# Rotary products of an inner attention added by TensorE while it turns them, and part of a layer norm moved from ScalarE to GpSimd

**Trace summary.** One profiled execution on the slowest core, in us unless ns is written; L12 is line 12 of the kernel. 1 busy time (PEld: TensorE's weight loads), 2 busy tenths in 40 slices (PEclk: granted clock), 3 DMA queues, 4 the chain that ended last, 5 costly groups with the idle time before them and its releaser, 6 DMA issues.

```text
span 1958.1 us, 30884 instructions; the slowest of 8 cores (1946.4 to 1958.1 us)
## 1 busy us (share of the span) xinstructions
PE 1762.0 (90%) x10880; PEld 833.3 (43%) x10880; DVE 945.3 (48%) x1689; ACT 857.6 (44%) x1477; POOL 862.0 (44%) x944
## 2 busy tenths in 40 slices
PE   2799999967678888999999999778889999999997
PEld 1345555533334444444444444334443444444443
DVE  0367777745688882222212212688882222123333
ACT  1478888855568782222011101468782222022211
POOL 2667777757998861111000014898861111012101
PEclk8899999988899998999999999899998999999999
DMA  9845554573485656652034351475656752036612
GB/s 174 203 84 103 103 107 100 100 157 82 88 131 112 124 104 124 126 104 55 1 56 77 57 88 28 81 131 111 127 105 118 128 104 54 22 68 148 145 57 94
DMA packets 329652, 195.01 MB, mean 100 GB/s; under 512 B 285996, under 2 KB 294700, under 8 KB 329312
## 3 DMA queue, kind: packets, MB, share of 16 engines
q0 software_dynamic: 33888, 93.12, 26.8%
q1 hardware_dynamic: 295616, 99.92, 24.9%
HBM read 172.32 MB, written 20.97 MB: 99 GB/s over the span
## 4 chain that ended last, share of the span: by engine, by line
PE 68%; POOL 11%; DVE 9%; DMA 6%; issue 3%; ACT 3%; SPq 0%; POOLq 0%; ACTq 0%; DVEq 0%
PE pX L1038 10%; PE pJ L821 7%; PE pJ L1038 6%; PE pJ L937 5%; PE pJ L1018 4%; PE pJ L1019 4%; PE pX L1019 4%; PE pX L1018 4%; PE pS L1019 4%; PE tbf L1019 4%; PE tr L1018 4%; PE pS L1018 4%; DMA o_pt<-o_p 3%; DVE cols L1343 2%; DMA wkT_bf<-wkT 2%
## 5 line engine op out<-in xcount | busy, mean ns | idle before, releaser
L561 POOL DMA_DIRECT2D w1bf<-w1p x112 | 62.8, 561 | 534.7 <-PE pX L1019 324.9
L937 PE MATMUL pJ<-i_wqkv,i_xT 128*128 128x512 bf16 x768 | 194.1, 398 | 40.4 <-DVE i_xT L1394 13.8
L1038 PE MATMUL pX<-w2bf,geglu 128*128 128x512 bf16 x880 | 201.2, 382 | 0.0
L1483 DVE SCALAR_TENSOR_TENSOR geglu<-pX,b1a_sb,gelu 128x512 bf16<-128x512 f32 x88 | 62.0, 746 | 241.6 <-PE pX L1019 241.6
L1226 ACT ACTIVATE gelu<-pJ,b1g_sb 128x512 f32<-128x512 f32 x88 | 55.7, 684 | 266.5 <-PE pJ L1019 266.5
L1226 ACT ACTIVATE gelu<-pS,b1g_sb 128x512 f32<-128x512 f32 (+1 forms) x88 | 55.6, 683 | 240.7 <-PE pS L1019 218.1
L1018 PE MATMUL pJ<-ln2T,w1bf 128*128 128x512 bf16 x352 | 134.5, 382 | 4.4 <-DVE x_sb L1416 2.3
L1019 PE MATMUL pJ<-ln2T,w1bf 128*128 128x512 bf16 x352 | 134.4, 382 | 0.0
L1018 PE MATMUL pX<-ln2T,w1bf 128*128 128x512 bf16 x352 | 133.4, 379 | 0.0
L1019 PE MATMUL pX<-ln2T,w1bf 128*128 128x512 bf16 x352 | 133.4, 379 | 0.0
L1038 PEld LDWEIGHTS pX<-w2bf,geglu 128*128 128x128 bf16 x880 | 83.7, 98 | 115.2 <-issue 25.5
(11 more groups left out here) (185 smaller groups left out, 3858.9 us busy)
## 6 DMA issues: line engine op xcount, KB each, us to landing
w1bf<-w1p POOLq DMA_DIRECT2D x76, 512.0 KB, 5.2
w2bf<-w POOLq DMA_DIRECT2D x42, 256.0 KB, 6.1
x_scratch<-x_sb POOLq DMA_DIRECT2D x16, 512.0 KB, 3.4
x1b<-x_scratch SPq DMA_DIRECT2D x16, 512.0 KB, 5.1
out<-x_sb SPq DMA_DIRECT2D x15, 512.0 KB, 3.4
h2B<-x_sb SPq DMA_DIRECT2D x32, 224.0 KB, 2.6
x_sb<-x POOLq DMA_DIRECT2D x1, 4096.0 KB, 83.6
i_rot<-rotpk SPq DMA_DIRECT2D x32, 128.0 KB, 2.5
```

Of the source, the lines that this page charges most:

```text
L561: pool.dma_start(FB[l].w1[n % 4][:, a * k:z * k], dram[f"w1p{l}"][ht][:, a * k:z * k]).then_inc(D_w1[n % 4], 16)
L937: last = pe.matmul(ps[:], B.xT[e % 2][:, x:x + 128], B.wqkv[:, o:o + INNER], start=(j == 0), stop=(j == 7))
L1038: last = pe.matmul(ps[:, 0:512], B.gg[0:kw, (ii * NHT + kk) * 128:(ii * NHT + kk) * 128 + 128], B.w2[0:kw, kk * D + n * 512:kk * D + n * 5 ...
L1483: dve.scalar_tensor_tensor(out, HB[ht % 2][v + half][0:ow, :].rearrange("p (t k) -> p t k", t=4), b1a[l][0:ow, ht:ht + 1], B.gl[half][0:ow ...
```

**Timings so far.**

| | before |
|---|---|
| median of 3 runs (lowest to highest) | 1965.87 us (1961.34 to 2138.82) |
| the profiled execution's own time | 1959.65 us |
| span of the profiled (slowest) core | 1958.1 us |
| spans of all 8 cores | 1946.4 to 1958.1 us |
| TensorE busy | 1762.0 us (90%) |
| VectorE busy | 945.3 us (48%) |
| ScalarE busy | 857.6 us (44%) |
| GpSimd busy | 862.0 us (44%) |
| mean granted TensorE clock by core | 0.967 to 0.974 |

**Reference program.**

```python
# DIM = 1024, DIM_HEAD = 64, HEADS = 8, INNER = 512, WINDOW = 512, DEPTH = 2
        def shift_token(t):
            t1, t2 = jnp.split(t, 2, axis=-1)
            t2 = jnp.pad(t2, ((0, 0), (1, 0), (0, 0)))[:, :-1]
            return jnp.concatenate([t1, t2], axis=-1)

        def l2norm(t):
            return t / jnp.clip(jnp.linalg.norm(t, axis=-1, keepdims=True), 1e-12)

        def rotary_xpos(q, k):
            n = q.shape[-2]
            half_idx = jnp.arange(0, DIM_HEAD, 2, dtype=jnp.float32)
            inv_freq = 1.0 / 10000.0 ** (half_idx / DIM_HEAD)
            t = jnp.arange(n, dtype=jnp.float32)
            freqs = t[:, None] * inv_freq[None, :]
            freqs = jnp.concatenate([freqs, freqs], axis=-1)
            base = (half_idx + 0.4 * DIM_HEAD) / (1.4 * DIM_HEAD)
            power = (t - n // 2) / float(WINDOW // 2)
            scale = base[None, :] ** power[:, None]
            scale = jnp.concatenate([scale, scale], axis=-1)
            cos, sin = (jnp.cos(freqs), jnp.sin(freqs))
            q = q * cos * scale + rotate_half(q) * sin * scale
            k = k * cos / scale + rotate_half(k) * sin / scale
            return (q, k)

        # local_attention: softmax over the last 512 keys, per head
    def _layer(x, wqkv, qs, ksc, wo, lg, lb, w1, b1, w2, b2):
            b, n, _ = x.shape
            h = shift_token(x)
            qkv = h @ wqkv
            q, k, v = jnp.split(qkv, 3, axis=-1)
            to_heads = lambda t: t.reshape(b, n, HEADS, DIM_HEAD).transpose(0, 2, 1, 3)
            q, k, v = (to_heads(q), to_heads(k), to_heads(v))
            q = l2norm(q) * qs
            k = l2norm(k) * ksc
            q, k = rotary_xpos(q, k)
            o = local_attention(q, k, v)
            o = o.transpose(0, 2, 1, 3).reshape(b, n, INNER)
            x = x + o @ wo
            h = shift_token(x)
            mu = h.mean(-1, keepdims=True)
            var = h.var(-1, keepdims=True)
            h = (h - mu) / jnp.sqrt(var + 1e-05) * lg + lb
            h = h @ w1 + b1
            a, g = jnp.split(h, 2, axis=-1)
            h = a * jax.nn.gelu(g, approximate=False)
            x = x + h @ w2 + b2
            return x
        for l in range(DEPTH):
            x = _layer(x, wqkv[l], q_scale[l], k_scale[l], wo[l], lg[l], lb[l], w1[l], b1[l], w2[l], b2[l])
```

**Patch.**

- GpSimd now works in the other order: it clamps the sums (a 128x8 operation that VectorE did), takes the power, multiplies the projection by it into an fp32 tile, and writes the two table products as two bf16 tiles h1 and h2. The fp32 addition is gone. It starts a row of k or q in step 3 or 6, after VectorE's sums, where the products had started in steps 2 and 4.
- TensorE adds the two tiles while it turns them: for each of the four blocks two matmuls against the identity accumulate into an fp32 PSUM bank, where one transpose into a bf16 view had been. VectorE evicts the turned tile from fp32. The turn of oT stays as it was.
- The turn of qT, and its eviction, move from step 1 to step 2. The sequence of the users of the banks pJ stays the same.
- The normalized rows of the first eight tiles of each layer (two operations of 128x512 each) are written by GpSimd in step 5, right after the root, and no longer by ScalarE in step 7. ScalarE still writes those of the other tiles.

```diff
-            t=[at(f"t{i}", INNER, F32, t + 2048 * i) for i in range(2)],
-            h=[at(f"h{k}", INNER, BF16, h + 1024 * i) for i, k in enumerate("kq")],
+            t=at("t", INNER, F32, t),
+            h=[[at(f"h{k}{n}", INNER, BF16, o + 1024 * n) for n in range(2)] for k, o in (("k", h), ("q", t + 2048))],
...
-    ITURNS = {1: ("qT", 1), 3: ("oT", -1), 7: ("kT", 2)}
+    ITURNS = {2: ("qT", 1), 3: ("oT", -1), 7: ("kT", 2)}
...
-        def rope(j, e):
+        def rows(j, e):
 
             B = IB[e // NT]
-            f, (t1, t2), ab = B.f[j], B.t, B.ab[e % 2]
-            o = 128 - 128 * j
-            if j or e:
-                pool.wait_ge((iG_q, iG_k)[j], e + j)
-            pool.wait_ge(iV_ab, e + 1)
-            own.mark(pool.tensor_tensor(per_head(t1, 8), per_head(f, 8), bass.AP(ab, o, [[256, 128], [0, 8], [1, 64]]),
-                                        ALU.mult)._wait_ge(*ip_done["kq"[j], e]))
-            own.mark(pool.tensor_tensor(bass.AP(t2, 0, [[512, 128], [64, 8], [32, 2], [1, 32]]),
-                                        bass.AP(f, 32, [[512, 128], [64, 8], [-32, 2], [1, 32]]),
-                                        bass.AP(ab, o + 64, [[256, 128], [0, 8], [32, 2], [1, 32]]), ALU.mult))
-            own.mark(pool.tensor_tensor(t1[:], t1[:], t2[:], ALU.add)._wait_ge(G_self, own.n))
-
-        def inner_normal(j, e):
-            B = IB[e // NT]
-            own.mark(pool.tensor_tensor(i_rn[j], i_ss[j], c_mhalf[:, 0:8], ALU.pow)._wait_ge(iV_ss, 2 * e + j + 1))
-            pool.tensor_tensor(per_head(B.h[j], 8), per_head(B.t[0], 8), spread(i_rn[j], 8), ALU.mult)._wait_ge(
-                G_self, own.n).then_inc((iG_k, iG_q)[j], 1)
+            f, t, ab, (h1, h2), o = B.f[j], B.t, B.ab[e % 2], B.h[j], 128 - 128 * j
+            own.mark(pool.tensor_scalar_max(i_ss[j], i_ss[j], 1.0e-24)._wait_ge(iV_ss, 2 * e + j + 1))
+            own.mark(pool.tensor_tensor(i_rn[j], i_ss[j], c_mhalf[:, 0:8], ALU.pow)._wait_ge(G_self, own.n))
+            own.mark(pool.tensor_tensor(per_head(t, 8), per_head(f, 8), spread(i_rn[j], 8), ALU.mult)._wait_ge(
+                G_self, own.n))
+            if j == 0:
+                pool.wait_ge(iV_ab, e + 1)
+            pool.tensor_tensor(per_head(h1, 8), per_head(t, 8), bass.AP(ab, o, [[256, 128], [0, 8], [1, 64]]),
+                               ALU.mult)._wait_ge(G_self, own.n)
+            pool.tensor_tensor(bass.AP(h2, 0, [[512, 128], [64, 8], [32, 2], [1, 32]]),
+                               bass.AP(t, 32, [[512, 128], [64, 8], [-32, 2], [1, 32]]),
+                               bass.AP(ab, o + 64, [[256, 128], [0, 8], [32, 2], [1, 32]]),
+                               ALU.mult).then_inc((iG_k, iG_q)[j], 1)
 
         def ln_root(l, i):
             e = l * NT + i
             if e >= 2:
-                pool.wait_ge(fA_ln, e - 1)
+                pool.wait_ge(f_ln, e - 1)
             rsqrt(f_mv[e % 2], f_rs[e % 2], f_nm[e % 2], fV_mv, e + 1, fG_rs)
+
+        def ln_rows(l, i):
+            e, B = l * NT + i, FB[l]
+            o = i % 4 * D
+            pool.tensor_scalar(B.ln4[:, o:o + 512], xt(i)[:, 0:512], f_rs[e % 2], f_nm[e % 2], ALU.mult, ALU.add)._wait_ge(
+                fG_rs, e + 1)
+            pool.tensor_scalar(B.ln4[:, o + 512:o + D], B.h2B[e % 2][:], f_rs[e % 2], f_nm[e % 2],
+                               ALU.mult, ALU.add).then_inc(f_ln, 1)
 
         def inner_step(l, it, p):
             L, B = l * NT, IB[l]
             e = L + it + 2
-            if p == 2 and ok(it + 2):
-                rope(0, e)
             if p == 3 and ok(it + 2):
-                inner_normal(0, e)
-            if p == 4 and ok(it + 2):
-                rope(1, e)
+                rows(0, e)
             if p == 5:
                 for i in range(8):
                     if LN_IT[i] == it:
                         ln_root(l, i)
+                        ln_rows(l, i)
             if p == 6 and ok(it + 2):
-                inner_normal(1, e)
+                rows(1, e)
...
                 pe.wait_ge(iV_o, 2 * e + 2)
-                src = B.ob
+                bank = turn_bank(k, e)
+                for j in range(4):
+                    last = pe.transpose(bank[:, j * 128:j * 128 + 128], B.ob[:, j * 128:j * 128 + 128], id16[:])
             else:
+
                 pe.wait_ge(iG_k if k == "kT" else iG_q, e + 1)
-                src = B.h["kq".index(k[0])]
-            bank = turn_bank(k, e)
-            for j in range(4):
-                last = pe.transpose(bank[:, j * 128:j * 128 + 128], src[:, j * 128:j * 128 + 128], id16[:])
+                bank = pJ[pj_bank[k, e]]
+                for j in range(4):
+                    for n in range(2):
+                        last = pe.matmul(bank[:, j * 128:j * 128 + 128],
+                                         B.h["kq".index(k[0])][n][:, j * 128:j * 128 + 128], id16[:],
+                                         start=(j == 0 and n == 0), stop=(j == 3 and n == 1))
             last.then_inc(iP_T, 1)
...
-            if p == 7:
-                for i in range(8):
-                    if LN_IT[i] == it:
-                        ln_tile(l, i)
...
         def inner_turned(k, e):
             B = IB[e // NT]
-            src = turn_bank(k, e)[:, 0:512]
+            src = pJ[pj_bank[k, e]].ap()
...
         def inner_sums(j, e):
             B = IB[e // NT]
-            own.mark(dve.tensor_reduce(i_ss[j], per_head(B.sq, 8), AX.X, ALU.add)._wait_ge(iA_sq, 2 * e + j + 1))
-            dve.tensor_scalar_max(i_ss[j], i_ss[j], 1.0e-24)._wait_ge(V_self, own.n).then_inc(iV_ss, 1)
+            if e:
+                dve.wait_ge((iG_k, iG_q)[j], e)
+            dve.tensor_reduce(i_ss[j], per_head(B.sq, 8), AX.X, ALU.add)._wait_ge(
+                iA_sq, 2 * e + j + 1).then_inc(iV_ss, 1)
...
-            if p in (1, 7) and ok(it + ITURNS[p][1]):
+            if p in (2, 7) and ok(it + ITURNS[p][1]):
```

More of the change, by code:

```diff
@@ L270, in build @@
     fV_z, fV_mv, fV_T, fV_gg, fV_x = [sem("fV_" + n) for n in ("z", "mv", "T", "gg", "x")]
-    fA_ln, fA_T, fA_g, fG_rs = [sem(n) for n in ("fA_ln", "fA_T", "fA_g", "fG_rs")]
+    f_ln, fA_T, fA_g, fG_rs = [sem(n) for n in ("f_ln", "fA_T", "fA_g", "fG_rs")]
     fP_T, fP_g, fP_a, fP_2 = [sem("fP_" + n) for n in ("T", "g", "a", "2")]
@@ L444, in shift @@
             if i >= 2:
-                sp.wait_ge(fA_ln, l * NT + i - 1)
+                sp.wait_ge(f_ln, l * NT + i - 1)
             for r, z in ((0, 112), (112, 127)):
@@ L945, in norm_turn @@
             if f == 0:
-                pe.wait_ge(fA_ln, l * NT + 4 * g + 4)
+                pe.wait_ge(f_ln, l * NT + 4 * g + 4)
             for jj in range(2):
@@ L979, in turn_ln @@
             if f == 0:
-                pe.wait_ge(fA_ln, 4 * G + 4)
+                pe.wait_ge(f_ln, 4 * G + 4)
             if k:
@@ L1171, in ln_tile @@
             act.activation(B.ln4[:, o + 512:o + D], B.h2B[e % 2][:], AF.Identity, bias=f_nm[e % 2],
-                           scale=f_rs[e % 2]).then_inc(fA_ln, 1)
+                           scale=f_rs[e % 2]).then_inc(f_ln, 1)
         def ln_out(l, G, f, bank, ready, n, done):
```

**Effect.** New time over old: 1.0151, so slower.

| | before | after |
|---|---|---|
| median | 1961.34 us (5 runs) | 1989.32 us (5 runs) |
| lowest | 1959.92 us | 1985.96 us |
| span of the profiled (slowest) core | 1958.1 us | 1986.3 us |
| ratio to before, 95% interval | 1 | 1.0151 (1.0129 to 1.0173) |

The change makes the kernel 1.5% slower, about 28 us, where 9 us less had been forecast. Medians are over all executions, and ratios leave out the few in which one die or both ran slower at a lower clock. Busy time fell on VectorE, ScalarE and GpSimd and the time rose, so the loss is waiting.

The account below looks back on a forecast made before the run. VectorE's queue and TensorE's own work were taken to set the inner attentions' period together; -8 to -14 us there and 2 to 3 us added in layer 1's first tiles gave about -9 us against 1962, so 1953 us, range 1932 to 1976.

Parts of the forecast that it names:

- The longer wait before GpSimd's first product fits into the two to five steps before the turns.: GpSimd in the inner attentions: its later start was claimed to fit before the turns; no time was added for it.
- The normalized rows on GpSimd: GpSimd's new norm rows: near 0.52 us each, by half of 1035 ns, about 1 us in half of the tiles.
- VectorE's queue and TensorE's own work set the period: Inner attentions: these two together were taken as the limit, at about 16.5 us a tile, no engine alone.
- VectorE's term: VectorE, each tile: two clamps fewer, -1.3 us; two evictions from fp32 grow from 0.42 to 0.6, +0.4 us.
- the 0.675 that was called an upper bound: VectorE's 675 ns residual addition from fp32 PSUM, taken as the most that an fp32 eviction could cost.
- the net term: VectorE, each tile: clamps lost and evictions grown together, -0.9 us.
- TensorE's term: TensorE, each tile: eight more small matmuls at 0.096 us, +0.8 us, against 2.2 us in which it idles.
- The way in which it might end on the other side: TensorE the real limit, waits not shrinking as qT turns in step 2: 0.8 us times 32 tiles plus waits, about 1990 us.
- The forecast gain: Whole kernel: about -9 us against 1962 us, mostly from a shorter period in the inner attentions.
- The sum: Period 0.3 to 0.5 us less over some 28 tiles, -8 to -14 us; layer 1's first tiles add 2 to 3.

**Why the prediction was wrong.**

The main cause of the 28 us is a ring of dependences through GpSimd: a way from an operation of one tile, through the engines it releases, back to the same operation of the next tile. With the change, all of GpSimd's work on a tile stands behind VectorE's sums of the squares of k: 14.45 us without a wait in a tile with a layer norm beside it. Its result, the turned qT, must be evicted before VectorE comes to the sums of the next k. The ring takes 17.73 us, and a tile before took 15.84 us; over both layers the last nine steps from tile to tile took 34 us more, and the first six 4 us less. With VectorE's sums of k put ahead of the eviction of qT and the maxima, and nothing else changed, the kernel took 1.0048 of the time before (1.003 to 1.0066), not 1.0151. With the normalized rows of the layer norm back on ScalarE, and the sums where the change has them, it took 1.0062 (1.0036 to 1.0087). With both it took 0.9963 (0.9939 to 0.9986).

Point by point:

- **The step that failed: "The longer wait before GpSimd's first product fits into the two to five steps before the turns."** The later start of GpSimd was put at nothing. The step compared each turn with its own product and didn't follow the loop round. In the old order the products of k started when the projection was evicted, ahead of the sums, so 3.8 us of GpSimd's work lay outside this ring. The new order removes an addition of 1.27 us from each row and puts both products behind the sums. GpSimd's busy time fell from 862 to 825 us, while its share in the chain that ended last rose from 11% to 18%, and it waited 26.1 us for the sums in the 100 us from 600 us on.
- **The normalized rows on GpSimd were called about 1 us, 0.52 us each, and left out of the sum.** They took 0.78 us each, 1.56 us a tile. The size came from half of a 128x1024 operation of 1.035 us, whose operands were constants; here scale and bias are read from columns, and no run shows whether that is the reason. The Trainium skill, page GPSIMD Engine Reference, section 3.1 Elementwise, puts a tight unrolled loop over 512 elements at 768 ns; the 778 ns of the trace agree, and the 1035 ns for 1024 elements are quicker than that rate. The size mattered less than the place: on the kernel before, moving these rows alone cost 1.48% (1.0119 to 1.0176 as a ratio). ScalarE's saved time bought nothing that shows against that: ScalarE has 2 us of the 60 us of the chain of before from 640 to 700 us.
- **"VectorE's queue and TensorE's own work set the period" held for before**, where the chain in nearly all the steady tiles has TensorE and VectorE only. But GpSimd, busy 84%, was taken to have room. The chain of waits names one path. The one through GpSimd was 0.07 us shorter: in the kernel before, GpSimd ends its product of q at 689.96 us and TensorE ends the projection ahead of the turn at 690.03, so almost nothing could be added. With the normalized rows on GpSimd and nothing else changed, a tile took 17.8 us instead of 15.8, and GpSimd, with about 16.3 us of work, still waited 1.23 us in each for the clamped sums. By this trace the ring set the pace and not the amount of work. A run that should have cut that ring, with the sums of k at the head of VectorE's step 1, confirms nothing: VectorE waited 63.0 us there for ScalarE's squares, and the kernel took 1.0213 of the time before.
- **VectorE's term was right for its operations and not for its queue.** The evictions grew from 0.42 to 0.69 us, not to 0.6, and above the 0.675 that was called an upper bound, so the net term was -0.8 us rather than -0.9. That would be 26 us in 32 tiles, but VectorE's busy time fell by 11.0 us only, from 945.3 to 934.3. Among what grew are small operations stretched beside GpSimd: the combines of 128x2 took 36.9 us in all instead of 30.5, the table products of 128x256 25.9 instead of 20.9. With both repairs the busy time fell by 25.4 us. With only the normalized rows back on ScalarE, many tiles take 16.7 us, and GpSimd isn't in their chain; two stretched operations are, of 1.27 and 1.07 us, which take 0.16 and 0.18 at the same places with both repairs. By the traces this is a second cause, and it was no term of the prediction. The Trainium skill, page VectorE: DVE Perf Modes, section Why PSUM operands drop a tier, has an fp32 operand in PSUM read at the base rate and a bf16 one up to twice as fast; 424 against 688 ns for 512 elements fit that.
- **TensorE's term was oversized and hardly mattered.** The eight small matmuls took 0.61 us where four had taken 0.38, so 0.5 us for each tile, not 0.8.
- **The way in which it might end on the other side had the right time and the wrong reason.** It said about 1990 us if TensorE were the real limit and the later turn of qT got in the way. With half of the matmuls of the turns left out, the kernel still took 1986.22 us, 1.0142 of before, and the kernel with both repairs keeps the later turn and is faster than before. That the time came near is luck.
- **The forecast gain exists, but not where it was put.** With both repairs the kernel took 1952.53 us, 7 us less than before, near the 9 us that the terms had summed to. That kernel doesn't move the normalized rows, and in the profiled executions only 3 us of the gain lie in the last nine steps from tile to tile of the two layers; 10 us lie in the first six. The sum had the period fall in 28 tiles and the first tiles of layer 1 lose. The agreement in size is in part luck. Two readings were a little off and changed nothing: 1962 us was called the lower two of three times, which are 1961.34 and 1965.87, and 16.5 us for a tile is a mean over a stretch in which most tiles take 15.8.

What stays open: how the small loss that is left with the sums of k first (1.0048) divides between the ring, which is still in the chain at 16.6 us a tile, and VectorE's stretched operations.

**What to carry to other kernels.**

In a software pipeline with in-order engines, add up the rings, not only the loads: from an operation of one tile, through every engine it releases, back to the same operation of the next tile. An engine that is 84% busy has no room if the ring through it is already as long as the period; here moving work behind the operation that closes the ring cost more than removing work gained. The chain that a profile shows is only the longest way: look also how much earlier the others arrive, here 0.07 us. When such a change disappoints, try the order of the queue that closes the ring first, at a place where its input is already there: in the old order, with the sums put at the head of step 1, that input wasn't there, and the move gave nothing back (1.0213 against 1.0148 of the time before).

**What the runs showed of the hardware.**

- Small VectorE operations on SBUF columns are stretched while some operations of GpSimd run beside them, and the reductions aren't. In the kernel before, from 640 to 700 us:

```profile
L1366 DVE TENSOR_REDUCE cols<-i_sq x8: 630/652/675, 646.5 to 697.3; 128x8 f32<-128x512 f32 x8
L1367 DVE TENSOR_SCALAR cols<-cols x8: 171/690/1267, 647.2 to 698.0; 128x8 f32<-128x8 f32 x8
```

  The columns are the shortest, median and longest duration in ns. The clamp of 128x8 takes 171 ns at its shortest and up to 1267 ns, as long as one of GpSimd's products; on GpSimd it takes 240 ns. The stretched ones end when GpSimd's operation does: in this trace, from 600 to 735 and from 1300 to 1435 us, the 32 combines of 128x2 that began beside one of the products of 128x512 all ended 14 to 19 ns after it. The 32 that began beside the power of 128x8, which takes 1.65 us, took 160 to 162 ns, so it held none of them up. The Trainium skill, page SBUF — State Buffer, section Who interferes with whom, names tensor_scalar among the operations that can wait for the port shared with GpSimd, and tensor_reduce as one that never does. These rows agree.
- TensorE's granted clock was lower in the slower kernel's stretch. In 1300 to 1400 us it was 0.92 in the kernel after, where TensorE was busy 84%, and 1.00 in the kernel with both repairs, where it was busy 91%; in the kernel before it was 1.00 at 88%. Full is 2.4 GHz, and what lies below is time at the level of 1.2 GHz. Over the whole run the means differ little (0.966 in the kernel after and 0.968 in the other two on the profiled core), so this goes with the loss and isn't shown to cause it.
